# Feed-forward and attention blocks merged, with preparation, statistics and result placed differently

## The edit

`layer2_ffn` and `last_layer` become one function, `last_layers`, with one block. On every engine the last layer's code stands behind that of the feed-forward. Five things move or change:

- The clearing of the key tiles, the constants and the folded weights stand, on VectorE, behind the normalised `x1`, and on TensorE behind the attention's projection. GpSimd's first two key products and first gated values stand ahead of the first power and normalisation. The buffers of the last layer share memory with `kz` and `vblk` of the feed-forward.
- The result `x1 * w` is one product `sq = x1 * w` ahead of the sum, and one multiply-add for each group behind it. The second matmul's sum lies in two banks and is released by halves, as are the result and the scatter.
- VectorE makes two add-backs, then statistics and moments of sequences 0 to 3, then the other six add-backs.
- The statistics of the other 28 sequences follow in the first seven units, four a unit; their moments are taken in unit 0 (sequences 4 to 7) and unit 6 (8 to 31).
- ScalarE makes one throw-away Gelu ahead of the feed-forward's first, and one throw-away Exp behind its last.

```diff
-def layer2_ffn(nc, K, A):
+def last_layers(nc, K, A, out):
+    START = ((0, G4), (G4, 2 * G4), (2 * G4, NB))
...
@@ buffers
-        kz = sb("kz", [P, H, NB * SEL])
-        vblk = sb("vblk", [P, NB, 2, HH * HD])
+        with nc.sbuf_tensor("f2_kz", [P, H, NB * SEL], F32) as kz, nc.sbuf_tensor("f2_vblk", [P, NB, 2, HH * HD], F32) as vblk:
+            pass
...
-        back_banks = (K.T[:, 0, :], K.T[:, 1, :], K.J[:, 0, :], K.J[:, 1, :], K.S[:, 0, :], K.S[:, 1, :], K.O[:, 0, :], K.O[:, 1, :])
+        back_banks = (K.T[:, 0, :], K.T[:, 1, :], K.J[:, 0, :], K.J[:, 1, :], K.O[:, 1, :], K.S[:, 0, :], K.S[:, 1, :], K.O[:, 0, :])
...
@@ TensorE
                 m.then_inc(event["attn_projected"], 1)
+                for ch in range(CH):
+                    nc.tensor.transpose(K.T[:, 0, ch * P:(ch + 1) * P], K.w["down_rows"][:, 0, ch * P:(ch + 1) * P], ident[:, :])
+                for ch in range(CH):
+                    m = nc.tensor.matmul(K.T[:, 1, ch:ch + 1], K.w["up_rows"][0:1, 1, ch * P:(ch + 1) * P], K.ones_row[0:1, 0:1],
+                                         start=True, stop=True)
+                m.then_inc(folded, 1)
...
-                        m = nc.tensor.matmul(K.O[:, 1, g * P:(g + 1) * P], hT[:, ch, g * P:(g + 1) * P], K.w["w2_2"][:, ch, :],
+                        m = nc.tensor.matmul(K.O[:, g // 2, P * (g % 2):P * (g % 2) + P], hT[:, ch, g * P:(g + 1) * P], K.w["w2_2"][:, ch, :],
                                              start=(ch == 0), stop=(ch == CH - 1))
-                m.then_inc(event["y"], 1)
-
-                pe.wait_ge(event["result"], 1)
+                    if g % 2:
+                        m.then_inc(event["y"], 1)
+
+                pe.wait_ge(prepared, 2)
                 for half in range(2):
+                    pe.wait_ge(event["result"], half + 1)
...
+                pe.wait_ge(x_done, 5)
                 turn_x(0)
+                pe.wait_ge(x_done, 7)
                 score(0)
+                pe.wait_ge(x_done, 8)
                 turn_x(1)
                 score(1)
...
@@ VectorE
                 tell("x1n")
-                v.wait_ge(event["y"], 1)
-                link(nc.vector.tensor_tensor(x1[:, :, :], x1[:, :, :], by_group(K.O[:, 1, :]), ALU.add))
-                link(nc.vector.tensor_tensor(x1[:, :, :], x1[:, :, :], bc(tabs[:, :, 8:9], [P, NG, D]), ALU.mult))
-                tell("result")
-                v.wait_ge(event["x_kept"], NB)
-                for half in range(2):
-                    for j in range(4):
-                        ...
-                    v.wait_ge(x_done, 4 * half + 4)
-                    for b in range(16 * half, 16 * half + 16):
-                        nc.vector.bn_stats(K.st6[:, b, :], K.x[:, b, :])
...
+                nc.vector.memset(kT3[:, :, :, :], 0.0).then_inc(rows_cleared, 1)
...
+                v.wait_ge(event["x1_turned"], 1)
+                link(nc.vector.tensor_tensor(sq[:, :, :], x1[:, :, :], bc(tabs[:, :, 8:9], [P, NG, D]), ALU.mult))
+                for half in range(2):
+                    v.wait_ge(event["y"], half + 1)
+                    for g in (2 * half, 2 * half + 1):
+                        m = nc.vector.scalar_tensor_tensor(out=x1[:, g, :], in0=K.O[:, half, P * (g % 2):P * (g % 2) + P],
+                                                           scalar=tabs[:, g, 8:9], in1=sq[:, g, :], op0=ALU.mult, op1=ALU.add)
+                    m.then_inc(event["result"], 1)
+                v.wait_ge(event["x_kept"], NB)
...
+                add_back(0)
+                add_back(1)
+                v.wait_ge(x_done, 2)
+                start_statistics(0, G4)
+                start_moments(0)
+                for i in range(2, 8):
+                    add_back(i)
+                v.wait_ge(x_done, 8)
...
                     if u + 1 < UNITS:
                         shift(u + 1)
+                    if u < 7:
+                        start_statistics(G4 * u + G4, G4 * u + 2 * G4)
+                    if u == 0:
+                        start_moments(1)
+                    if u == 6:
+                        start_moments(2)
...
@@ ScalarE
                 keep_rows(24, NB)
+                nc.scalar.activation(warm[:, 0:1], K.neg_half[:, 0:1], ACT.Gelu_apprx_tanh)
...
+                nc.scalar.activation(warm[:, 1:2], K.neg_half[:, 0:1], ACT.Exp)
                 copy_query(0)
...
@@ GpSimd
                 def rstd(t):
                     own = slice(G4 * t, G4 * t + G4)
+                    pool.wait_ge(start_chain, 7 * min(t, 2) + 7)
...
-                pool.wait_ge(ln_chain, 7)
-                rstd(0)
-                normalise(0)
                 pool.wait_ge(constants_set, 4)
                 pool.wait_ge(heads_scaled, 4)
                 keys(0)
-                normalise(1)
                 keys(1)
                 gated_values(0)
+                rstd(0)
+                normalise(0)
+                normalise(1)
                 for b in range(NB):
-                    if b % G4 == 0 and b + G4 < NB:
+                    if b == 1:
+                        rstd(1)
+                    if b > 0 and b % G4 == 0 and b + G4 < NB:
                         rstd(b // G4 + 1)
...
-        layer2_ffn(nc, K, A)
-        last_layer(nc, K, A, out)
+        last_layers(nc, K, A, out)
```

More of the change, by code:

```diff
@@ L2354, in layer2_ffn @@
     ROUND = 1.5 * 2.0 ** 23
+    UNITS = 2 * NB
+    C = 32
+    T = TURNS4
+    N = CH * T
+    START = ((0, G4), (G4, 2 * G4), (2 * G4, NB))
     TWO_PI = (6.28125, 0.0019350051879882812, 3.0199159795074593e-07)
@@ new lines, in last_layers @@
+        upd = sb3("upd", [P, 2, D])
+        ln_sum = sb3("ln_sum", [P, G4])
+        ln_gap = sb3("ln_gap", [P, G4])
+        ln_m2 = sb3("ln_m2", [P, G4])
+        row_mean = sb3("row_mean", [P, NB])
+        row_rstd = sb3("row_rstd", [P, NB])
+        rows = sb3("rows", [P, G4, D])
+        rowsT = sb3("rowsT", [P, 2, G4 * P])
+        hidden = sb3("hidden", [P, 2, G4 * P])
+        w_con = sb3("w_con", [P, CH, D])
+        h_bias = sb3("h_bias", [P, CH])
+        y_bias = sb3("y_bias", [P, D])
@@ new lines, in last_layers @@
+        warm = sb3("warm", [P, 2])
+        start_stats = sem3("start_stats")
+        start_chain = sem3("start_chain")
+        rstd_ready = sem3("rstd_ready")
+        keys_loaded = [sem3(f"keys_loaded{k}") for k in range(4)]
+        rows_cleared = sem3("rows_cleared")
+        constants_set = sem3("constants_set")
+        heads_scaled = sem3("heads_scaled")
+        keys_ready = sem3("keys_ready")
+        values_ready = sem3("values_ready")
+        xn_ready = sem3("xn_ready")
+        xn_turned = sem3("xn_turned")
@@ L2433, in layer2_ffn, with scores @@
+        y_done = sem3("y_done")
+        stored = sem3("stored")
+        def scores(u):
+            return K.S if u % 2 == 0 else K.J
         with nc.Block() as block:
@@ L2577, in _ @@
                                     m.then_inc(event["scattered"], 1)
[L2579 to L2614, removed]
-                for half in range(2):
[L2616 to L2645, removed]
+                pe.wait_ge(heads_scaled, 4)
@@ new lines, in turn_x, with score @@
+                def turn_x(b):
+                    pe.wait_ge(xn_ready, b + 1)
+                    need(pe, normed, b - 3)
+                    for h in range(2):
+                        m = nc.tensor.transpose(K.O[:, 1, h * P:(h + 1) * P], xn[:, b % 2, 2 * h:2 * h + 2, :], ident[:, :])
+                    m.then_inc(xn_turned, 1)
+                def score(u):
+                    b, h = divmod(u, 2)
+                    if h == 0:
+                        pe.wait_ge(query_ready, b + 1)
+                        pe.wait_ge(keys_ready, b + 1)
+                    need(pe, shifted, u - 1)
+                    bank = scores(u)
+                    for e in range(2):
+                        own = slice(64 * e, 64 * e + 33)
+                        m = nc.tensor.matmul(bank[:, e, :], qT[own, b % 2, h, :], kz3[own, b % 2, h, :, :], start=True, stop=True)
+                    m.then_inc(scores_ready, 1)
@@ new lines, in turn, with values @@
+                def turn(u):
+                    pe.wait_ge(exp_ready, u + 1)
+                    need(pe, turned_copied, u)
+                    if u == 0:
+                        pe.wait_ge(prepared, 2)
+                    for i in range(8):
+                        m = nc.tensor.transpose(K.T[:, i // 4, (i % 4) * P:(i % 4 + 1) * P], exp[:, u % 2, i, :], ident[:, :])
+                    m.then_inc(turned, 1)
+                def values(u):
+                    b, h = divmod(u, 2)
+                    pe.wait_ge(turned_copied, u + 1)
+                    if h == 0:
+                        pe.wait_ge(values_ready, b + 1)
+                        need(pe, sums_copied, b)
+                    for i in range(8):
+                        r, j = 2 * h + i // 4, i % 4
+                        m = nc.tensor.matmul(K.O[C * j:C * j + C, 0, r * P:(r + 1) * P], vx[:, b % 2, 4 * r + j, :],
```

(147 more changed lines are left out.)

305 lines of the change are left out of this document (78 added, 227 removed).

## The program it belongs to

```python
def _layernorm(x, axis=-1, eps=1e-05):
    m = jnp.mean(x, axis=axis, keepdims=True)
    v = jnp.var(x, axis=axis, keepdims=True)
    return (x - m) / jnp.sqrt(v + eps)

# _L2_ffn_ref: 15 of 128 tokens of each sequence are selected, attended, and put back
x1 = x_sel + o
x2 = x1 + jax.nn.gelu(rmsnorm(x1, ln2) @ w1) @ w2
proc = x2 * w_sel[..., None]
out = jnp.zeros_like(x).at[bidx, sel_idx].set(proc)
return out + x * (1.0 - sel_mask)[..., None]

# _L3_xattn_ref: 16 heads of 8, no projections
Q = _split_heads(query, NUM_HEADS) * dh ** (-0.5)
logits = jnp.einsum('bhqd,bhkd->bhqk', Q, Kh) + b
logits = logits + MASK_VALUE * (1.0 - valid)[:, None, None, :]
weights = jax.nn.softmax(logits, axis=-1)
out = jnp.einsum('bhqk,bhkd->bhqd', weights, Vh)

# _L3_ffn_ref: expand to 512, butterfly, gelu, butterfly, contract
# (here both butterflies have already been folded into up_rows and down_rows)

x = x + jnp.tanh(g_ffn[2]) * _L2_ffn_ref(_layernorm(x, axis=-1), ...)
x = x + jnp.tanh(g_xattn[3]) * _L3_xattn_ref(ctx_2048, _layernorm(x, axis=-1), L3_xattn_b, itok_Bx1_68_817)
x = x + jnp.tanh(g_ffn[3]) * _L3_ffn_ref(_layernorm(x, axis=-1), ...)
```

## Where the time went without the edit

| | before |
|---|---|
| median of 3 runs | 1434.94 us |
| the profiled execution's own time | 1431.99 us |
| its span | 1430.2 us |
| mean granted TensorE clock | 0.966 |
| TensorE (PE) busy | 1326.3 us (93%) |
| VectorE (DVE) busy | 1076.7 us (75%) |
| ScalarE (ACT) busy | 695.2 us (49%) |
| GpSimd (POOL) busy | 650.7 us (46%) |

### One profiled run, no edit

How to read it: one execution, slowest core, us unless ns; L and a number is a source line. 1 busy time by engine, 2 the same in 40 slices (tenths; PEclk the granted TensorE clock), 3 DMA queues, 4 the chain that set the end, 5 groups by cost and what they waited for, 6 DMA issues and landing times. The chain is left out here.

```text
span 1430.2 us, 28835 instructions
## 1 busy us (share of the span) xinstructions
PE 1326.3 (93%) x11043; PEld 992.1 (69%) x11043; DVE 1076.7 (75%) x2364; ACT 695.2 (49%) x1092; POOL 650.7 (46%) x838
## 2 busy tenths in 40 slices
PE   6999979999899889999999999999957659999999
PEld 4677747777566678888888888888835436666666
DVE  5887756787788578888888888887656278888842
ACT  3666634445433144444444444444425327878843
POOL 3555537443355414444444444443430046878631
PEclk9999989999999999999999999999988659999999
DMA  7252113331223300000100011100000000000001
GB/s 217 88 159 75 54 60 132 108 118 61 61 64 88 77 5 23 23 23 29 32 27 23 24 38 38 38 24 8 1 8 1 1 12 11 13 13 13 7 23 37
DMA packets 57499, 66.52 MB, mean 47 GB/s; under 512 B 8538, under 2 KB 44228, under 8 KB 56980
## 3 DMA queue, kind: packets, MB, share of 16 engines
q1 hardware_dynamic: 56096, 64.15, 14.9%
q10 hardware_dynamic: 1268, 0.53, 0.1%
HBM read 62.09 MB, written 2.49 MB: 45 GB/s over the span
## 5 line engine op out<-in xcount | busy, mean ns | idle before, releaser
L2288 POOL TENSOR_TENSOR l_exp<-l_exp,l_rec 128x1024 f32<-128x1024 f32 x64 | 121.5, 1899 | 311.7 <-DVE l_rec L2107 311.7
L1967 PE MATMUL J<-ctxT,w_wkv 128*128 128x128 f32 x1024 | 124.4, 280 | 2.7 <-DVE l_gbias L2083 2.7
L1967 PEld LDWEIGHTS J<-ctxT,w_wkv 128*128 128x128 f32 x1024 | 118.4, 194 | 6.6 <-issue 2.8
L1980 PE MATMUL J<-w_wkv,ctxT 128*128 128x512 f32 x256 | 120.6, 593 | 0.0
L2105 DVE TENSOR_REDUCE l_rec<-l_exp 128x8 f32<-128x1032 f32 x64 | 78.6, 1228 | 47.1 <-ACT l_exp L2235 47.1
L2091 DVE TENSOR_REDUCE l_top<-S 128x8 f32<-128x1024 f32 x64 | 78.0, 1219 | 24.9 <-PE S L2007 24.5
L2230 ACT COPY l_qT<-J 128x512 f32<-128x512 f32 x64 | 37.6, 587 | 114.5 <-PE J L1995 114.5
L2221 ACT ACTIVATE l_kT<-J,l_neg_nullk 128x512 f32<-128x512 f32 x64 | 43.6, 681 | 85.2 <-PE J L1967 85.2
L3160 ACT ACTIVATE l_exp<-l_exp 128x1024 f32<-128x1024 f32 x64 | 67.7, 1058 | 33.7 <-DVE l_exp L3083 33.7
L2235 ACT ACTIVATE l_exp<-l_exp 128x1032 f32<-128x1032 f32 x64 | 68.2, 1065 | 20.5 <-DVE l_exp L2097 19.0
L2027 PEld LDWEIGHTS O<-l_expT,l_vals 128*64 128x64 f32 x1024 | 54.6, 136 | 33.8 <-ACT l_expT L2239 30.1
(11 more groups left out here) (482 smaller groups left out, 3492.0 us busy)
## 6 DMA issues: line engine op xcount, KB each, us to landing
m_spread<-m_kept SPq DMA_DIRECT2D x32, 512.0 KB, 5.5
ctxT<-in_ctxT SPq DMA_DIRECT2D x64, 128.0 KB, 3.6
m_spread<-m_kept SPq DMA_DIRECT2D x32, 256.0 KB, 4.9
l_fold_w<-in_up_w SPq DMA_DIRECT2D x9, 512.0 KB, 4.0
l_fold_w<-in_down_w SPq DMA_DIRECT2D x9, 512.0 KB, 3.9
ctx<-in_ctx SPq DMA_DIRECT2D x8, 512.0 KB, 5.2
w_wkv<-in_L_xattn_Wkv SPq DMA_DIRECT2D x1, 2048.0 KB, 8.9
l_kT<-in_ctxT SPq DMA_DIRECT2D x64, 32.0 KB
```

The lines of the kernel that those rows point to most:

```text
L1967: m = nc.tensor.matmul(K.J[:, i, t * P:(t + 1) * P], K.w["wkv2"][:, j, f:f + P], ctxT[:, b % 4, j, :], start=(j == 0), stop=(j == 1))
L1980: m = nc.tensor.matmul(K.J[:, 0, :], ctxT[:, b % 4, j, :], K.w["wkv2"][:, j, f:f + 512], start=(j == 0), stop=(j == 1))
L2288: nc.gpsimd.tensor_tensor(exp[:, s, :, 0:P], exp[:, s, :, 0:P], bc(rec[:, s, :].unsqueeze(2), [P, NT, P]), ALU.mult)\
```

## Expected

TensorE waits 21.75 us for a serial VectorE chain between feed-forward's sum and first scores; the loop keeps it full. -13.9 + 2 - 0.5 = -12.4 us gives 1422.5 us, range 1418.5 to 1426.5.

## Measured

New time over old: 0.992, so faster.

The kernel after the change takes 1423.05 us (median of 4 runs, 1421.5 to 1425.08); beside it the kernel before took 1434.62 us (1434.25 to 1435.0). That is 11.6 us less, a ratio of 0.992 with a 95% interval of 0.9903 to 0.9937.

A forecast was written before the change was run, and what follows sets the result against it.

The forecast's parts named there:

- The first scores 13.9 us earlier: Between feed-forward's sum and first attention scores: seventh add-back ends near 1150.1 us and releases the scores, 13.9 us earlier.
- the forecast's own terms up to the seventh add-back: On VectorE from 1143.2 us: two add-backs 1.41 us, four statistics 0.8, moments 1.0, six add-backs 4.2; seventh ends near 1150.1.
- Preparation in VectorE's idle time and the key product off the path: Before the sum: about 4.5 us of preparation fits VectorE's 12.44 us idle time; the key product leaves the path.
- Statistics off the path: Only four statistics (0.8 us) stay ahead of the first scores; 28 (5.6 us) move into the first seven units.
- The result by halves: Behind the feed-forward's sum: by halves, the scatter starts at about 1142.3 us instead of 1143.83.
- 2 us given back within the loop: First seven units: 28 statistics (5.6 us) and two sets of moments (about 1.8), partly hidden by VectorE, charged 2 us.
- 0.5 us from a shorter stretch at the lower clock: At the loop's start: a shorter pause may shorten the slow stretch, bringing up to 4 us; counted as 0.5 us.

The follow-up runs named there:

- the three that leave out work: Changed kernel without unit 6's moments: 1420.49 us; without statistics of units 1 to 6: 1419.04; without statistics of units 5, 6 and unit 6's moments: 1417.48.

## Afterwards

### Why the prediction was right

The main cause of the 11.6 us is that a serial chain on VectorE, GpSimd and the key load was taken out of the stretch in which TensorE waits for the last layer's first scores. From the end of the feed-forward's sum to those scores the traces have 21.75 us before and 7.75 us after, 14.0 us less; 2.1 us of that are given back between the sixth and the fourteenth unit, and the rest of the loop runs as before (222.58 and 222.75 us). The kernel took 1423.05 us, and the kernel before 1434.62 us beside it.

Point by point:

- **The first scores 13.9 us earlier.** Measured 14.0. The step that held best is the order of what remains: the seventh add-back ends the wait, 7.8 us behind the sum in the forecast and 7.75 us in the trace. Power, normalisation and query copy did fit beside it, but only just: the query copy ended 0.06 us ahead of the add-back, so shortening the last add-backs alone would have brought 0.06 us more. Part of the fine agreement is luck. The first add-back was put 0.9 us behind the sum and came 1.19 us behind it, and the forecast's own terms up to the seventh add-back add up to 7.6 us and not 7.8.
- **Preparation in VectorE's idle time and the key product off the path.** It stands from 1134.07 to 1138.5 us, ahead of the sum at 1142.00. With the preparation alone put behind the add-backs, in the same single block, the gap grew to 15.11 us and the kernel took 1430.31 us (the kernel before took 1435.89 us beside it). So it is not the missing block boundary that brings the gain.
- **Statistics off the path.** With all 32 put ahead of the loop again the gap grew to 17.34 us and the kernel took 1429.28 us (again beside 1435.89 us). For both of these the medians confirm the direction and about two thirds of the size: as ratios they lose some 5.3 and 4.6 us, where the gap and the loop of their traces give 7.1 and 7.4. The spread of the runs (5.9 and 8 us) leaves the rest open.
- **The result by halves.** Forecast as about 1.5 us. With the result whole again the gap was 9.46 us, 1.71 more. The single costs (9.59, 7.36 and 1.71 us) add up to 18.7 and not to 14.0. The key path (clearing, load, key product) runs beside the moments, power, normalisation and query copy that follow the statistics: as long as one is long, taking out the other brings less. From the last statistics' end to the first scores it was 7.11 us before, and 4.46 us with all statistics ahead but the preparation early. The late key path is thus worth 2.65 us on top of late statistics, and 9.59 + 1.71 + 2.65 = 13.95.
- **2 us given back within the loop.** Measured 2.08, and where it was said: VectorE has room for the statistics at the lower clock, is busy 9.90 and 9.79 us of 10 after the clock's rise, and in the second of these windows TensorE idles 1.58 us. The mechanism held; the size was set and not worked out from the rows, so that it met 2.08 is luck. With the earlier rise of the clock that most traces of changed kernels show, the same loss is 2.46 us: the eight units from the sixth scores on took 23.87 us with all statistics ahead of the loop in place of 26.33; without those of units 1 to 6 23.98; with those of units 0 to 4 alone, and no moments in unit 6, 24.34. So the statistics of the two units behind the rise and the moments that follow them make up most of it, and moments alone, without the statistics, cost 0.11 us.
- **0.5 us from a shorter stretch at the lower clock.** In the trace of the changed kernel this step missed. The stretch did shrink, from about 34 us (1150 to 1184) to about 24 us (1150 to 1174), but all of it was taken from the pause, in which TensorE has nothing to do. Behind the first scores the granted clock stayed at 0.50, the level of 1.2 GHz, for 20 us in both traces, and first to sixth scores took 19.35 and 19.43 us. Left out, the sum would have read -11.9 us, against 11.6 measured. Whether the shorter pause brings something on average stays open: of the five traces with a gap of 7.75 to 9.46 us four have the rise earlier (first to sixth scores in 16.66 to 17.47 us), and of the three with a gap of 15.11 to 21.75 us one has (16.98 us). That is too few to tell a trend from chance.

The stretch at 1.2 GHz begins within a pause in which TensorE did nothing for 4.6 us (after) or 11.3 us (before). The Trainium skill, page "TensorE: Matmul & The Clock Gate", section "Part 1: The HAM clock gate (the "warmup" mystery)", says that "the default state is throttled, and activity releases the throttle", and that the point at which the clock rises varies between runs of the same kernel. The traces agree with both, in direction: the same code took 16.7 to 19.4 us for its first five units. They show, too, that the release can come late: in the two windows of 10 us from 1155 us on, after the change, TensorE was busy 9.88 and then 10.00 us at a granted clock of 0.50 and 0.56.

The two throw-away activations of the change brought nothing that the traces show; they were not taken out alone. The loads for them take 1.28 us each; before, they fell into waits of ScalarE for TensorE (0.86 us left over at the first Gelu) and for VectorE (0.23 us left over at the first Exp), so neither was on the path. The Trainium skill, page "ScalarE: Activation LUTs", section "What ACT_TABLE_LOAD costs", gives about 1283 ns for the load, and the rows agree.

### What to carry to other kernels

Where two stages meet, list what the first instruction of the second stage really needs, and count the distance between two events in the trace (here the last matmul of one stage and the first scores of the next) rather than busy shares. Work taken from such a gap is best put where the engine is idle before it; put into a loop that follows it is free only as long as that engine has room, and the room has to be read at the clock that the loop will run at. Changes that shorten chains running beside each other do not add up: undone one by one, these three cost 18.7 us where together they brought 14.0.

### What the runs showed of the hardware

The stretch at the lower clock behind the pause lasted about 34, 24, 27, 31, 17, 17, 17 and 17 us in the eight traces (before, after, statistics ahead, preparation late, result whole, and the three that leave out work), and the clock rose about 13.4 to 20.2 us after the first scores. A later rise costs 1.9 to 2.8 us: first to sixth scores took 19.35 to 19.43 us with it, and 16.66 to 17.47 us with an earlier one. What decides between them these runs do not tell. How long the clock stayed low behind the first scores does not follow from the pause ahead of them either: it was about 20 us after a gap of 7.75 and of 21.75 us, and 14 us after one of 17.34.

The same executions reach the feed-forward's first GpSimd operation between 1063.76 and 1071.29 us, although no edit changes the code up to there. That spread of 7.5 us is over half of the gain, so one profiled span is no measure of a change of this size, while the gap within a trace repeated to 0.01 us: it was 7.75, 7.76, 7.75 and 7.75 us in the four kernels that share it.
